# A new order of operations in the shared-expert and routing loop of a Mamba and mixture-of-experts block

### What does this kernel compute?

```python
x = x + ga * _L0_attn_ref(h, ...)                 # _rmsnorm(h, final_norm_w) at its end
h = _layernorm(x, axis=-1) * (1 + cb) + sb
# _L0_ffn_ref:
var = jnp.mean(jnp.square(hidden_states), axis=-1, keepdims=True)
normed = hidden_states * jax.lax.rsqrt(var + 1e-08) * norm_weight
shared = jnp.maximum(normed @ sw1 + sb1, 0.0) @ sw2 + sb2
flat = normed.reshape(-1, d)
probs = jax.nn.sigmoid(flat @ router_w.T)
scores, idx = jax.lax.top_k(probs, TOPK)
w = scores / (jnp.sum(scores, axis=-1, keepdims=True) + 1e-06)
...
h = jnp.maximum(jnp.einsum('td,edh->teh', flat, ew1) + eb1[None, :, :], 0.0)
eo = jnp.einsum('teh,eho->teo', h, ew2) + eb2[None, :, :]
routed = jnp.einsum('teo,te->to', eo, comb)
return shared + routed.reshape(b, s, -1)
x = x + gb * (that)
```

### Which lines change?

The same small functions are called in another order in `front` on TensorE, ScalarE and VectorE. Some move to another iteration: the shared down product of a block and its eviction (`shared_down`, `shared_result`) from iteration i to i + 1 of TensorE and ScalarE, as does `positions` on TensorE; the first two up products to the iteration before; on VectorE `halves` 0 and 1, `compare`, `halve`, `modulate`, `scale` and `add_mamba` one iteration ahead, and `add_shared` one iteration ahead as well, to the end of its block's own. No instruction, tile, semaphore or wait is added or removed. GpSimd's program stays.

```diff
--- before.py
+++ after.py
@@ -753,37 +753,37 @@
             def front(i):
 
                 if 0 <= i - 1 < NB:
-                    turn_base(i - 1)
-                if 0 <= i < NB:
-                    shared_up(i, 0)
+                    positions(i - 1)
+                if 0 <= i - 1 < NB:
+                    shared_down(i - 1, 0)
+                if 1 <= i + 1 < NB:
+                    variance(i + 1)
                 if 2 <= i + 2 < NB:
-                    mean(i + 2)
-                if 0 <= i < NB:
-                    shared_up(i, 1)
-                if 0 <= i < NB:
-                    positions(i)
-                if 1 <= i + 1 < NB:
-                    square_mean_of_m(i + 1)
-                if 0 <= i < NB:
-                    shared_down(i, 0)
+                    square_mean_of_h(i + 2)
+                if 0 <= i - 1 < NB:
+                    shared_down(i - 1, 1)
+                if 0 <= i - 1 < NB:
+                    shared_down(i - 1, 2)
+                if 0 <= i - 1 < NB:
+                    shared_down(i - 1, 3)
                 if 0 <= i < NB:
                     shared_up(i, 2)
                 if 0 <= i < NB:
+                    turn_tokens(i)
+                if 0 <= i < NB:
                     shared_up(i, 3)
                 if 1 <= i + 1 < NB:
+                    square_mean_of_m(i + 1)
+                if 2 <= i + 2 < NB:
+                    mean(i + 2)
+                if 0 <= i - 1 < NB:
+                    turn_base(i - 1)
+                if 1 <= i + 1 < NB:
                     logits(i + 1)
-                if 2 <= i + 3 < NB:
-                    square_mean_of_h(i + 3)
                 if 0 <= i + 1 < NB:
-                    turn_tokens(i + 1)
-                if 0 <= i < NB:
-                    shared_down(i, 1)
-                if 0 <= i < NB:
-                    shared_down(i, 2)
-                if 0 <= i < NB:
-                    shared_down(i, 3)
-                if 1 <= i + 2 < NB:
-                    variance(i + 2)
+                    shared_up(i + 1, 0)
+                if 0 <= i + 1 < NB:
+                    shared_up(i + 1, 1)
 
             def turn_slots(i):
 
@@ -1207,33 +1207,33 @@
                 if 1 <= i + 1 < NB:
                     root_x(i + 1)
                 if 0 <= i < NB:
-                    shared_relu(i, 0)
-                if 0 <= i - 1 < NB:
-                    keep_base(i - 1)
+                    shared_relu(i, 1)
+                if 2 <= i + 2 < NB:
+                    root_h(i + 2)
                 if 1 <= i + 1 < NB:
                     square_m(i + 1)
                 if 0 <= i < NB:
-                    shared_relu(i, 1)
+                    shared_relu(i, 2)
+                if 0 <= i - 1 < NB:
+                    shared_result(i - 1)
                 if 1 <= i + 1 < NB:
                     root_m(i + 1)
-                if 0 <= i < NB:
-                    shared_relu(i, 2)
                 if 2 <= i + 3 < NB:
                     square_h(i + 3)
                 if 0 <= i < NB:
+                    put_tokens(i)
+                if 1 <= i + 1 < NB:
+                    halve(i + 1)
+                if 0 <= i - 1 < NB:
+                    keep_base(i - 1)
+                if 0 <= i < NB:
                     shared_relu(i, 3)
+                if 0 <= i + 1 < NB:
+                    shared_relu(i + 1, 0)
                 if 1 <= i + 1 < NB:
                     exp_logits(i + 1)
                 if 2 <= i + 2 < NB:
                     square_x(i + 2)
-                if 2 <= i + 3 < NB:
-                    root_h(i + 3)
-                if 1 <= i + 1 < NB:
-                    halve(i + 1)
-                if 0 <= i < NB:
-                    shared_result(i)
-                if 0 <= i + 1 < NB:
-                    put_tokens(i + 1)
 
             def high_slots(i):
 
@@ -1620,37 +1620,37 @@
             def front(i):
 
                 if 0 <= i < NB:
-                    compare(i)
-                if 0 <= i - 1 < NB:
-                    add_shared(i - 1)
-                if 1 <= i < NB:
-                    halve(i)
-                if 0 <= i < NB:
                     ranks(i)
                 if 2 <= i + 2 < NB:
-                    add_mamba(i + 2)
+                    centre(i + 2)
                 if 0 <= i < NB:
                     choose(i)
                 if 1 <= i + 1 < NB:
-                    modulate(i + 1)
-                if 0 <= i < NB:
-                    halves(i, 0)
+                    halve(i + 1)
                 if 0 <= i < NB:
                     routing_weight(i)
-                if 0 <= i < NB:
-                    halves(i, 1)
-                if 2 <= i + 2 < NB:
-                    centre(i + 2)
-                if 1 <= i + 1 < NB:
-                    scale(i + 1)
-                if 0 <= i < NB:
-                    slot(i)
                 if 0 <= i < NB:
                     halves(i, 2)
                 if 0 <= i < NB:
                     halves(i, 3)
                 if 0 <= i + 1 < NB:
+                    halves(i + 1, 0)
+                if 0 <= i < NB:
+                    slot(i)
+                if 0 <= i + 1 < NB:
                     probability(i + 1)
+                if 1 <= i + 2 < NB:
+                    modulate(i + 2)
+                if 0 <= i + 1 < NB:
+                    halves(i + 1, 1)
+                if 0 <= i + 1 < NB:
+                    compare(i + 1)
+                if 0 <= i < NB:
+                    add_shared(i)
+                if 2 <= i + 3 < NB:
+                    add_mamba(i + 3)
+                if 1 <= i + 2 < NB:
+                    scale(i + 2)
 
             def t_(ins, own):
```

### What does the profiler show before the change?

One profiled execution on the slowest core, in us unless ns is written; L12 is line 12 of the kernel. 1 busy time (PEld: TensorE's weight loads), 2 busy tenths in 40 slices (PEclk: granted clock), 3 DMA queues, 4 the chain that ended last, 5 costly groups with the idle time before them and its releaser, 6 DMA issues.

```text
span 1088.1 us, 20653 instructions
## 1 busy us (share of the span) xinstructions
PE 948.3 (87%) x6072; PEld 543.3 (50%) x6072; DVE 959.5 (88%) x1769; ACT 846.6 (78%) x1604; POOL 777.4 (71%) x942
## 2 busy tenths in 40 slices
PE   5799999999999999999999999985888759999970
PEld 4344554454445544544554445443455537777750
DVE  6799999999999999999999999975888948888855
ACT  4699999899999998999899989974777625555530
POOL 1289989998998999888877886873355643666660
PEclk9799999999999999999999999998899969999995
DMA  5010232224222322100000000000011136776628
GB/s 151 17 27 13 73 140 71 71 80 152 72 71 85 128 76 86 64 3 3 4 10 2 4 4 4 4 2 1 20 35 35 40 116 190 233 229 224 226 89 231
DMA packets 57422, 83.93 MB, mean 77 GB/s; under 512 B 17562, under 2 KB 37664, under 8 KB 57312
## 3 DMA queue, kind: packets, MB, share of 16 engines
q1 hardware_dynamic: 52320, 74.13, 21.3%
q0 software_dynamic: 4992, 8.48, 2.3%
HBM read 44.99 MB, written 37.83 MB: 76 GB/s over the span
## 4 chain that ended last, share of the span: by engine, by line
PE 28%; ACT 22%; POOL 21%; issue 17%; DVE 8%; DMA 2%; SPq 1%; POOLq 1%; DVEq 0%; ACTq 0%
ACT E L976 3%; POOL dtx L1788 3%; POOL own L1820 3%; PE bank L468 3%; ACT xbc L1081 3%; PE bank L689 2%; POOL yt L1842 2%; PE bank L546 2%; POOL xw L1795 2%; PE bank L703 2%; PE bank L701 2%; PE bank L700 2%; ACT L1070 2%; POOL y L1846 2%; PE bank L690 2%
## 5 line engine op out<-in xcount | busy, mean ns | idle before, releaser
L1449 DVE SCALAR_TENSOR_TENSOR cv<-bank,PAR,cv 128x511 f32<-128x511 f32 (+2 forms) x384 | 276.5, 740 | 6.1 <-ACT cv L988 2.0
L976 ACT ACTIVATE E<-bank 128x512 f32<-128x512 f32 x256 | 144.5, 603 | 44.7 <-PE bank L532 40.1
L1465 DVE SCALAR_TENSOR_TENSOR M<-E,bank 128x512 f32<-128x512 f32 x256 | 170.2, 676 | 1.4 <-ACT E L976 0.4
L1917 POOL DMA_INDIRECT RS<-y,XR x92 | 99.5, 1082 | 78.1 <-DVE y L1697 53.6
L468 PE MATMUL bank<-hn,WA 128*128 128x512 f32 x256 | 142.5, 640 | 3.5 <-DVE cv L1449 3.5
L1842 POOL TENSOR_TENSOR yt<-yt,ti 128x384 f32<-128x384 f32 x64 | 64.1, 1002 | 74.4 <-DVE ti L1522 74.4
L1910 POOL DMA_INDIRECT XS<-stage,IDX x64 | 68.5, 1071 | 56.5 <-DVE run L1424 39.2
L1173 ACT ACTIVATE hr<-bank,W1B 128x512 f32<-128x512 f32 x92 | 63.5, 690 | 56.7 <-PE bank L691 48.9
L1612 DVE TENSOR_TENSOR hL<-hr,hH 128x512 fp32r<-128x512 f32 x124 | 86.9, 701 | 4.3
L1788 POOL TENSOR_TENSOR dtx<-xtok,DTW 128x256 f32<-128x256 f32 x128 | 79.8, 623 | 12.0 <-ACT xtok L996 8.1
L1846 POOL TENSOR_TENSOR y<-yt,zs 128x512 f32<-128x512 f32 x64 | 82.2, 1284 | 5.0
(11 more groups left out here) (239 smaller groups left out, 2586.2 us busy)
## 6 DMA issues: line engine op xcount, KB each, us to landing
XS<-PADT SPq DMA_DIRECT2D x32, 520.0 KB, 4.8
W1B<-WD SPq DMA_DIRECT2D x23, 514.0 KB
W2B<-WD SPq DMA_DIRECT2D x23, 512.5 KB
WD<-WS SPq DMA_DIRECT2D x16, 512.0 KB, 2.9
XR<-XS SPq DMA_DIRECT2D x23, 260.0 KB
RW<-w_in SPq DMA_DIRECT2D x18, 256.0 KB, 4.9
xin<-x_in SPq DMA_DIRECT2D x4, 512.0 KB, 8.5
PC<-p SPq DMA_DIRECT2D x128, 6.0 KB
```

The costliest lines, as they stand in the source:

```text
L976: f(E[i % 2][:, :], bank[2 + i % 2][:, :], ACT.Exp).then_inc(e_a, 1)
L1449: stt(out=cv[t][:, s:L], in0=src[:, 0:L - s], scalar=PAR[:, bass.ds(cw + 3 - s, 1)], in1=cv[t][:, s:L], op0=ALU.mult, op1=ALU.add).then_in ...
L1465: stt(out=M[i % 4][:, :].rearrange("p (n t) -> p n t", n=4), in0=E[i % 2][:, :].rearrange("p (n t) -> p n t", n=4), scalar=1.0, in1=bank[5 ...
L1917: nc.gpsimd.indirect_dma_start(RS[:, :], bass.IndirectOffsetOnAxis(ap=XR[i % XD][:, (c + 1) * ROW - 1:(c + 1) * ROW].bitcast(I32), axis=0) ...
```

### What were the times without the change?

| | |
|---|---|
| median of 3 runs | 1091.5 us (1089.98 to 1092.3) |
| the profiled execution | 1089.98 us, span 1088.1 us |
| TensorE busy (matmul) | 948.3 us, 87% |
| VectorE busy | 959.5 us, 88% |
| ScalarE busy | 846.6 us, 78% |
| GpSimd busy | 777.4 us, 71% |
| mean granted TensorE clock | 0.961 |

### Did it help?

Run time went up by 0.97%.

The changed kernel takes 1100.8 us (median of 6 runs, 1096.7 to 1102.2) against 1090.7 us for the kernel before in the same comparison: ratio 1.0097, 95% interval 1.0078 to 1.0117. It is 10 us slower, where 1089.0 us was forecast. Later runs are given by their ratio to the kernel before in their own comparison; a difference between two ratios is turned into us by 1090.7. The profiled execution has a span of 1097.2 us, 9.1 more than before.

The account below looks back on a forecast made before the run. The prediction took VectorE to bound the stage and summed 1091.5 - 5.4 (steady periods) + 3.9 (later first load) - 1.0 (stalls removed at the loop's start) = 1089.0 us, range 1082.5 to 1095.5.

Parts of the forecast that it names:

- The bound: Reordered stage, steady periods: VectorE, busy 13.79 and 13.67 us of 15.60 and 14.80, sets the period.
- the gain of 0.9 us in each of six full periods: Reordered stage: VectorE's idle time falls to about 0.6 us a period, saving 5.4 us over six periods.
- The fill: Start of the loop: taken as 0, yet the sum has 1.0 us gained from stalls removed there.
- an earlier variance product: TensorE at the start of the loop: making this product sooner removes stalls, 1.0 us gained.
- the drain: End of the stage: slot numbers 4.0 us later in VectorE's order move the first load 3.9 us relative to VectorE's end.
- the other side: Slower case: roots and products queue on TensorE, gain only 0.3 us a period, full 3.9 us lost; 1093.6 us; slower 0.29.

### Why was the prediction wrong?

**The main cause of the loss is TensorE's granted clock in the reordered stage.** From 790 to 870 us it is 0.86 on average in the changed kernel and 0.96 in the old one. Eight useless matmuls an iteration, put where TensorE waits anyway, held it at 1.00 and brought the time from 1100.8 to 1091.2 us, where it can't be told from the kernel before (ratio 1.0017, interval 0.9994 to 1.0039). At full clock a period of the new order, from one block's slot numbers to the next's, is 14.4 us, and where the clock falls for 6.8 us it is 16.1 to 16.5. The way from the clock to the time is in the trace: in the new order the down product of a block stands on TensorE behind the mean product and two up products of the next block, and VectorE, the bounding engine, needs the buffer that it reads. That chain takes 5.5 us at full clock and 7.7 with a fall, and VectorE then waits 2.3, 1.6 and 1.8 us in the three long periods and not at all in a short one. These 5.8 us are the whole length by which the three exceed 14.4 us each. The single runs point the same way: over the whole span the mean granted clock was 0.946 to 0.954 in ten executions of the changed kernel, 0.956 to 0.967 in those of the kernel before, and 0.962 to 0.967 with the eight matmuls.

The Trainium skill, page "TensorE: Matmul & The Clock Gate", Part 1, says that "the default state is throttled, and activity releases the throttle". The trace of the new order agrees: work without any use raised the granted clock. The same page gives starts 426.7 ns apart for 512 columns at 1.2 GHz, and this trace has 0.43 us.

**The bound and the full-clock period were nearly right.** The forecast was that VectorE, with 13.7 us of work, bounds a period of 14.7 to 15.6 us, and that the new order leaves it 0.6 us idle, a period of 14.3. The full-clock period came out at 14.4 us, 0.8 idle. VectorE's wait of 0.51 us for the evicted down product, which the new order was to remove, is gone from the steady periods.

**The step that failed is the gain of 0.9 us in each of six full periods, 5.4 us.** The six together are 91.9 us where they were 87.9 (both rounded): a loss of 3.9 us. Two things were wrong in it. The forecast let VectorE alone set the period and held TensorE's order harmless, at the clock that the old order was granted; three of the periods had a fall and were 16.1 to 16.5 us long. And only five were full: the sixth was 12.5 us already in the old order, as the work for later blocks runs out, and is 14.1 in the new one. The first five lost 2.4 us and the sixth 1.6. A row of the old profile spoke against the first: its 15.6 us period had a clock of 0.89 and 13.30 us of TensorE work, its 14.8 us period 1.00 and 11.97. In the changed kernel's long period TensorE is busy 14.2 of 16.1 us. With the clock held up and the slot numbers moved earlier besides, the first five periods took 70.5 us, 4.9 less than in the old order. So with the clock held up and that one function moved, the steady gain is about the 0.9 us a period of the forecast.

**The fill was wrong in sign.** The fill is the start of the loop, up to block 0's slot numbers. The forecast took it as 0 in one place and as 1.0 us gained in its sum, from an earlier variance product. That product moved from the end of one TensorE iteration to near the start of the next, ahead of most of the down products, and the first one did come earlier (763.0 instead of 765.8 us). But block 0's slot numbers came 5.1 us later, at 780.5 instead of 775.5. Of that, 3.8 us is work that VectorE now does ahead of them. The forecast had this, as 4.0 us, in its cost of the drain, and it must not be counted twice. What it had not is 1.6 us more of waiting on VectorE (6.6 instead of 5.0 us up to there); the clock was at its lower level for about 10 us of that stretch, where it was 7 before.

**The drain was right in kind and mis-sized.** The drain is what the first expert load comes later than VectorE's end. Later slot numbers were to move it by 3.9 us; it moved by 2.5. The last two blocks' scatters do run back to back, as forecast, but they did so in the old order too: it is block 6's slot numbers that set the load, and the sixteen scatters and what follows them took 1.0 us less. With the slot numbers moved ahead of four VectorE operations the kernel took 1093.7 us, 6.3 us less, where 2.3 were expected. At full clock the period fell from 14.4 to 13.9 us too, and two periods instead of three had a fall. The expert stage took 1.1 us longer, which the forecast did not have; its cause is not shown.

**The two causes overlap in the time.** By the medians, matmuls in the gap gave 8.7 us, earlier slot numbers 6.3 us, and both together 8.7 us again, not 15. The runs do not split the loss in a clock part and an order part that add up. They bound it: holding up the clock alone recovers all that can be told from noise, with up to 0.4% still possible. The one profiled execution with the eight matmuls alone is a long one and recovers only 3.3 of the 9.1 us of the span, so for its shorter ones the gain is known from the whole time and not stage by stage. The profiled execution with both edits recovers 8.7 us, with the clock at 1.00 from 790 to 870 us.

**The forecast of the other side was too mild.** It gave 1093.6 us, for a gain of only 0.3 us a period behind products that queue, and the full cost of the drain. It had the queueing, but not a clock that falls.

**What stays open** is why the new order is granted the lower clock more often. The first idea was its one long TensorE gap in each period. It does not hold. With the gap split into 0.67 and 1.23 us the clock still averaged 0.88 and the time was 1100.2 us. With the gap left open at 1.5 to 1.8 us and the eight matmuls placed elsewhere the clock was 1.00, and the time 1104.7 us, where those matmuls stand in the chain that VectorE waits for. In the changed kernel itself a gap of 2.29 us was followed by no fall, and one of 1.67 us was. More matmuls alone do not decide it either: with nine added to each iteration of the old order the clock still fell once and averaged 0.96, as without them, and the kernel took 1099.6 us. A reorder that raises the clock to 1.00 without added work was not found.

### What carries over to other kernels?

Where two engines are both busy over 80% of a loop, price a new order at both clocks of TensorE: add up its work in one period at the lower level for a few microseconds, and see whether it still fits beside the bounding engine. Look for the product on TensorE that the bounding engine needs next, and count what stands ahead of it: that chain is what a fall stretches. A small operation that releases a long chain on another engine (here the slot numbers ahead of 8 x 1.28 us of scatters) belongs ahead of work that may have to wait, not behind it. Count only those periods as full that have the full work in them. Where a profile shows the clock falling in a busy loop, a few matmuls of a constant in an idle gap are a cheap test of what the clock costs, if they are shorter than the gap; look at the granted clock of that run before reading its time, as it may fall all the same.

### What was not expected of the hardware?

In the steady periods a fall of the clock lasted 6.8 us in the new order and 3.4 us in the old one, with TensorE busy during most of both. The clock fell in a loop in which TensorE was busy about 80% of each full-clock period (11.5 of 14.4 us), and idle gaps of 1.6 to 2.4 us were the longest in it. In the new order, adding 1.8 us of matmuls an iteration held it at 1.00 for 80 us, with a gap of 1.5 to 1.8 us still in each steady period of the loop. Nine matmuls an iteration in the gaps of the old order did not: the clock stayed at 0.96 over the same 80 us.
